# A four-stage vision kernel: the next pair's first normalisation moved into the last attention block, and denominators summed over three key tiles

## The chip, the cores and the metric

The kernel runs on one core of a Trainium2 chip. The metric is device time in microseconds (us) of one execution; before the change it is 9113.98 us, the median of three runs from 9096.83 to 9121.54. One further execution was profiled, and all rows of a trace come from it.

## The reference

The input x has 32 images of 64 channels and 56 x 56 pixels. Four stages follow one another, each with its own small weights:

```
L0: windows of 7 x 7 tokens; LayerNorm over channels; attention with 4 heads of 16 in each window,
    softmax; projection; residual; LayerNorm; MLP 64-128-64 with exact Gelu; residual
L1: 8 x 8 patches split into a 2 x 2 mean (low) and the rest (high); a 1 x 1 convolution, a batch
    normalisation and a leaky ReLU for each; out = upsample(low) + high
L2: of 64 channels the 38 with the largest gate are masked by a 5 x 5 box around their maximum
    and rescaled
L3: full self-attention over N = 56 * 56 = 3136 pixels, queries and keys of 8 channels:
    energy = q . k;  attn = softmax(energy);  out = v . attn + x
```

All of it is float32.

## The kernel before

Two images make a pair and fill the 128 partitions (64 channels each); the 16 pairs follow one another. Every engine has its own program, written by hand in the order in which it runs, and the engines meet by semaphores alone. No scheduler orders anything: a wait at the head of an engine's program holds all that stands behind it.

A pair passes these stages. First comes the normalisation `norm(0)` over 8 strips of 7 rows (392 pixels): TensorE subtracts the channel mean with the matrix `center` (L635), ScalarE squares the result and copies it window by window (L440, L442), TensorE takes the mean of the squares (L640), ScalarE takes logarithm and exponential to get the inverse deviation (L446, L450), VectorE scales (L989, `normalise`). GpSimd meanwhile adds the projection's bias to all of x (L365). Then a loop over strips does the window attention: queries and keys (L656, L661), scores (L683), row maximum, subtraction, sums and inverse on VectorE (L995 to L1017), exponentials on ScalarE (L481), a multiplication by the inverse on GpSimd (L371), transposes, values, projection, residual. A second normalisation (`norm(1)`), the MLP with Gelu (L748, L515, L754), L1 and L2 follow.

L3 has two passes. In the first, chunks of scores (`score_chunk`, L825, 448 columns each) are made only for their row maxima, which VectorE takes (L1175). In the second pass a block is 448 queries against all keys, 7 blocks a pair. A block has 25 steps, one for each tile of 128 keys (the last has 64): TensorE makes the next tile's transposed scores (`scores3`, L847), ScalarE takes the exponential into the ring `p` (L594), TensorE multiplies by the values (`numerators`, L858). For the denominators GpSimd first adds tiles two by two (L408; the odd last tile by L413), and TensorE sums each result over the keys with a matrix of ones (`denominators`, L869); the table `DENS` says in which step. Chunks for later blocks are dealt out over the steps of blocks 0 to 5 by `chunks(b, t)`; block 6 has none. The last denominators of a block wait until step 1 of the next; then VectorE inverts them (L1225, `invert`), TensorE spreads the inverse over the channels (L877, `spread_inverse`), and VectorE scales and adds to y (L1233, L1236, `finish`).

Behind the last block of a pair there is no next block, so its denominators, inverse and spread stand at the end, and the next pair's `norm(0)` behind them on TensorE. Loads of ScalarE's function tables are placed automatically: one where the next function is not in the loaded set.

Of the kernel before, what the change touches and what calls it, by code (L numbers as in the profile page):

```python
# [34 lines left out]
N = H * W  # L35
# [31 lines left out]
RING = 5  # L67
SUMS = TILES // 2
# [4 lines left out]
BOXES = 3  # L73
AHEAD = 2
# [125 lines left out]
def program(nc, a, out, pairs=PAIRS):  # L200

    es = ExitStack()
    with es:
# [43 lines left out]
        hidden, warm = sb("hidden", [64, 1]), sb("warm", [64, 2])  # L247
# [6 lines left out]
        psum2 = sb("psum2", [128, RS, 2, BQ])  # L254
# [10 lines left out]
        s_xb = sem("x_biased")  # L265
# [13 lines left out]
        s_p2s, s_dn, s_sp = map(sem, ("p_pair_sums", "denominator_mm", "inverse_spread"))  # L279
# [47 lines left out]
        ZEROED = 19  # L327
# [89 lines left out]
        def _(act):  # L417

            act.wait_ge(s_fold, 1)
            act.wait_ge(s_w, WEIGHTS_IN)  # L420
            for b, col in enumerate((MG, MB)):
# [4 lines left out]

            for pr in range(pairs):
                def norm(which):
                    n0 = pr * 2 * STRIPS + which * STRIPS
                    for s in range(STRIPS + 1):  # L430
                        if s < STRIPS:
# [3 lines left out]
                            src = ps[:, s % 2, 0:SC]  # L435
                            dst = sq[:, s % 2, :]
# [846 lines left out]
```

## Time and profile before

| | |
|---|---|
| median of the runs | 9113.98 us |
| the profiled execution | 9104.85 us, span 9103.1 us |
| TensorE matmuls busy | 8018.3 us (88%) |
| VectorE busy | 5570.9 us (61%) |
| ScalarE busy | 4965.2 us (55%) |
| GpSimd busy | 3947.5 us (43%) |
| chain that ended last | TensorE 67%, VectorE 15%, ScalarE 7%, GpSimd 5% |

The shares are averages over stages with different limits. The chain of waits is followed back from the last instruction, and TensorE holds two thirds of it. The share of a stage is read from the busy time in its own stretch, and the price of one instruction from the start of one to the start of the next in the timeline, since a matmul's own duration overlaps with its neighbours.

### The profile page before, as it was taken

How to read it: one execution, taken by the hardware profiler on the slowest of the kernel's cores; microseconds unless marked ns; L12 is line 12 of the kernel's file. 1: busy time of each engine (PE TensorE's matmuls, PEld its weight loads, DVE VectorE, ACT ScalarE, POOL GpSimd, SP SyncE). 2: the span in 40 equal slices, each digit the busy share in tenths (PEclk: the TensorE clock that was granted, in tenths of full speed). 3: DMA queues.
4: the chain of work that ended last, by engine and by line, in shares of the span. 5: the costliest groups of instructions: out<-in, count | busy, mean ns of one | idle time of the engine just before them, and what ended most of it. 6: DMA issues, size and time to landing. Idle time of an engine off the chain costs nothing.

```text
span 9103.1 us, 241633 instructions
## 1 busy us (share of the span) xinstructions
PE 8018.3 (88%) x105962; PEld 4130.9 (45%) x105962; DVE 5570.9 (61%) x9800; ACT 4965.2 (55%) x9349; POOL 3947.5 (43%) x2198
## 2 busy tenths in 40 slices
PE   5898988989889898998979989799897988979889
PEld 3444544445434454453544535445354453544534
DVE  3656747567475674755747567475664756657566
ACT  4455554645546555564555645556465564655645
POOL 1452634526345263452624526245262542625436
PEclk9898998989989999998999989889898998989989
DMA  0000000000000000000000000000000000000000
GB/s 12 9 9 8 2 9 9 9 8 2 16 2 9 8 2 16 2 9 8 2 15 2 9 8 2 15 2 9 8 2 15 2 9 8 2 15 2 9 1 9
DMA packets 14555, 67.83 MB, mean 7 GB/s; under 512 B 8672, under 2 KB 9408, under 8 KB 9408
## 3 DMA queue, kind: packets, MB, share of 16 engines
q1 hardware_dynamic: 13504, 52.37, 1.5%
q8 instruction: 836, 13.70, 0.6%
q14 instruction: 215, 1.76, 0.1%
HBM read 26.67 MB, written 25.69 MB: 6 GB/s over the span
## 4 chain that ended last, share of the span: by engine, by line
PE 67%; DVE 15%; ACT 7%; POOL 5%; issue 5%; SPq 1%; POOLq 0%; DMA 0%; ACTq 0%; DVEq 0%
PE ps L858 20%; PE ps L825 11%; PE ps L847 10%; PE ps L869 5%; DVE nm L1175 5%; POOL psum L408 3%; DVE nmax L995 3%; PE ps L754 2%; PE ps L748 2%; PE ps L635 2%; DVE ex L1004 2%; PE ps L640 2%; PE ps L786 2%; PE ps L683 2%; PE ps L656 2%
## 5 line engine op out<-in xcount | busy, mean ns | idle before, releaser
L1175 DVE TENSOR_REDUCE nm<-ps 128x1 f32<-128x448 f32 x5600 | 3326.1, 621 | 1201.3 <-PE ps L825 1180.4
L408 POOL TENSOR_TENSOR psum<-p 128x896 f32<-128x896 f32 x1344 | 2823.5, 2101 | 2192.1 <-ACT p L594 2192.1
L594 ACT ACTIVATE p<-ps 128x448 f32<-128x448 f32 (+1 forms) x5600 | 2734.5, 541 | 1894.2 <-PE ps L847 1839.9
L858 PE MATMUL ps<-p,vt 128*32 128x448 f32 x22400 | 2749.5, 543 | 7.5 <-ACT acc L601 6.0
L825 PE MATMUL ps<-kst,qst 96*32 96x448 bf16 x21952 | 2274.1, 376 | 111.8 <-DVE nm L1175 110.8
L847 PE MATMUL ps<-qst,kst 99*32 99x448 bf16 x21952 | 1717.6, 356 | 13.2 <-ACT qst L582 13.2
L825 PEld LDWEIGHTS ps<-kst,qst 96*32 96x32 bf16 x21952 | 701.1, 96 | 1227.1 <-DVE nm L1175 526.5
L847 PEld LDWEIGHTS ps<-qst,kst 99*32 99x32 bf16 x21952 | 717.5, 97 | 671.0 <-ACT p L594 209.7
L858 PEld LDWEIGHTS ps<-p,vt 128*32 128x32 f32 x22400 | 754.2, 111 | 424.3 <-ACT p L594 75.6
L869 PE MATMUL ps<-psum,ones 128*32 128x224 f32 x10752 | 824.7, 353 | 36.6 <-POOL psum L413 36.6
L371 POOL TENSOR_TENSOR ex<-ex,rden 128x784 f32<-128x784 f32 x256 | 414.4, 1641 | 1007.5 <-DVE rden L1017 1007.5
L869 PEld LDWEIGHTS ps<-psum,ones 128*32 128x32 f32 x10752 | 378.9, 110 | 471.4 <-issue 360.5
L388 POOL TENSOR_TENSOR za<-za,lowy 128x224 f32<-128x224 f32 x224 | 149.2, 686 | 987.3 <-ACT zr L527 987.1
L1225 DVE RECIPROCAL inv<-ps 128x224 f32<-128x224 f32 x112 | 173.7, 1551 | 617.9 <-PE ps L869 617.9
L995 DVE TENSOR_REDUCE nmax<-ps 128x16 f32<-128x784 f32 x256 | 248.3, 970 | 457.4 <-PE ps L683 457.4
L481 ACT ACTIVATE ex<-ex 128x784 f32<-128x784 f32 x256 | 223.5, 873 | 458.6 <-DVE ex L1004 458.6
L786 PE MATMUL ps<-y,wqk 128*96 128x448 f32 x224 | 157.0, 793 | 218.4 <-DVE y L1168 196.4
L694 PE MATMUL ps<-c_ident,ex 128*128 128x128 f32 x2048 | 294.3, 290 | 55.5 <-ACT pt L485 55.5
L683 PE MATMUL ps<-k,q 32*64 32x98 f32 x8192 | 239.5, 270 | 98.1 <-issue 75.3
L398 POOL TENSOR_TENSOR parts<-rest,parts 32x448 bf16<-32x448 f32 x112 | 117.3, 1048 | 438.6 <-ACT parts L555 438.6
L748 PE MATMUL ps<-xc,wfc 128*128 128x392 f32 x512 | 256.8, 592 | 51.1 <-DVE xc L1054 51.1
L515 ACT ACTIVATE hid<-ps,vec 128x392 f32<-128x392 f32 x256 | 148.6, 587 | 261.4 <-PE ps L748 261.2
(187 smaller groups left out, 8436.2 us busy)
## 6 DMA issues: line engine op xcount, KB each, us to landing
x<-in_x SPq DMA_DIRECT2D x16, 1568.0 KB, 6.4
out<-y SPq DMA_DIRECT2D x16, 1568.0 KB, 5.1
vec<-in_qkv_b SPq DMA_DIRECT2D x24, 0.1 KB, 1.5
sel<-in_sel SPq DMA_DIRECT2D x1, 144.0 KB, 2.4
spread<-in_spread SPq DMA_DIRECT2D x1, 128.0 KB, 2.5
wproj<-in_proj_w SPq DMA_DIRECT2D x8, 4.0 KB, 1.7
wfc<-in_fc_w SPq DMA_DIRECT2D x3, 32.0 KB, 2.0
wqk<-in_WqT SPq DMA_DIRECT2D x6, 2.0 KB, 1.9
```

What stands on the lines that cost most here:

```text
L371: nc.gpsimd.tensor_tensor(probs, probs, rden[:, g, :, :].unsqueeze(3).broadcast_to([128, HP, 2 * DUO, T]), ALU.mult).then_inc(s_pn, 1)
L408: nc.gpsimd.tensor_tensor(psum2[:, kk % RS, :, :], p[:, 2 * kk % RING, :, :], p[:, (2 * kk + 1) % RING, :, :], ALU.add).then_inc(s_p2s, 1)
L594: nc.scalar.activation(p[0:m, t % RING, i, :], ps[0:m, score_bank(b, t, i), 0:BQ], ACT.Exp).then_inc(s_p, 1)
L683: last = mm(ps[TP * (w % 2):TP * (w % 2) + TP, h, d * 2 * T:(d + 1) * 2 * T], q[r, w, :], k[r, :, w, :], start=True, stop=True)
L748: mm(ps[:, 4 + u % 2, 0:SC], wfc1[:, u % 2, :], xc[:, s * SC:s * SC + SC], start=True, stop=True).then_inc(s_f1, 1)
L786: mm(ps[0:KP, 0, 0:EC], wqk[:, :], y[:, c * EC:c * EC + EC], start=True, stop=True).then_inc(s_qk, 1)
L825: last = mm(ps[r:r + 32, chunk_bank("chunk", n), 0:EC], qst[0:KP, i, g * MT + r:g * MT + r + 32], kst[0:KP, i, e * EC:e * EC + EC], start= ...
L847: last = mm(ps[r:r + 32, score_bank(b, t, i), 0:BQ], kst[:, i, t * MT + r:t * MT + r + 32], qst[:, i, b * BQ:b * BQ + BQ], start=True, sto ...
L858: last = mm(ps[r:r + 32, 4, 0:BQ], vt[:, t, r:r + 32], p[:, t % RING, r // C, :], start=t == 0, stop=t == TILES - 1)
L869: last = mm(ps[32 * r:32 * r + 32, 5, 0:QD], ones32[:, :], psum2[:, k % RS, r // 2, r % 2 * QD:r % 2 * QD + QD], start=k == 0, stop=k == S ...
L995: v.tensor_reduce(nmax[:, g, :, :], ps[:, 2 * g:2 * g + 2, 0:SC].rearrange("p b (x t) -> p b x t", t=T), X_AXIS, ALU.max, negate=True).the ...
L1175: v.tensor_reduce(nm2[0:m, g, i, e:e + 1], ps[0:m, chunk_bank("chunk", n), 0:EC], X_AXIS, ALU.max).then_inc(s_m, 1)
```

## The change

The change has four parts. The first normalisation of the next pair moves into the last block of the second pass: from step 4 on, every second step holds one centering and one variance matmul between the scores and the numerators. VectorE now does the copy and the square, ScalarE the logarithm and exponential strip by strip, and the matrices have one PSUM bank each. The next pair's first queries, keys and scores stand around the last denominators and the spread of their inverse. GpSimd adds three tiles to one sum, in two dependent additions, so that a block has 8 groups of denominators (and 17 additions) where it had 12 (and 13); the ring `p` grows from 5 to 7 tiles. The function tables are loaded by hand, logarithm and exponential from one set, Gelu from another. Besides, the bias is added to x strip by strip.

On TensorE, in the middle of the last block of a pair. L847 are scores, L858 numerators, L869 denominators. Before:

```order
L847 MATMUL ps<-qst,kst 32x448 x8
L858 MATMUL ps<-p,vt 32x448 x4
L869 MATMUL ps<-psum,ones 32x224 x4
L847 MATMUL ps<-qst,kst 32x448 x8
L858 MATMUL ps<-p,vt 32x448 x4
```

The same place after the change. L896 are scores, L907 numerators, L918 denominators, L661 centering, L668 variance:

```order
L896 MATMUL ps<-qst,kst 32x448 x8
L907 MATMUL ps<-p,vt 32x448 x4
L896 MATMUL ps<-qst,kst 32x448 x8
L661 MATMUL ps<-x,c_center 128x392
L668 MATMUL ps<-sq,c_mean 128x392
L907 MATMUL ps<-p,vt 32x448 x4
L918 MATMUL ps<-psum,ones 32x224 x4
```

Two full-width matmuls have come in between scores and numerators of every second step, and denominators stand in every third step instead of every second.

On TensorE, at the end of the last block and behind it. L877 is the spread, L635 centering, L640 variance, L656 queries, L661 keys, L683 scores of the window attention. Before:

```order
L858 MATMUL ps<-p,vt 32x448 x4
L869 MATMUL ps<-psum,ones 32x224 x4
L877 MATMUL ps<-inv,spread 128x224 x2
L635 MATMUL ps<-x,c_center 128x392 x2
L640 MATMUL ps<-sq,c_mean 128x392
```

After; L907 are the last numerators, L680 queries, L687 keys, L699 scores of the window attention, L926 the spread, L734 values:

```order
L907 MATMUL ps<-p,vt 32x448 x8
L680 MATMUL ps<-xc,wq 128x392
L687 MATMUL ps<-xc,wk 128x392
L918 MATMUL ps<-psum,ones 32x224 x4
L699 MATMUL ps<-k,q 64x98 x16
L926 MATMUL ps<-inv,spread 128x224 x2
L699 MATMUL ps<-k,q 64x98 x16
L734 MATMUL ps<-wv,xc 49x64 x16
```

The sixteen matmuls of the normalisation are gone from behind the spread; queries and keys now stand ahead of the last denominators, and the scores on both sides of the spread.

The diff, cut to its core:

```diff
-RING = 5
-SUMS = TILES // 2
+RING = 7
+SUMS = TILES // 3
+ADDS = 2 * SUMS + 1
...
-DENS = {5: 0, 6: 1} | {2 * k + 3: k for k in range(2, SUMS - 1)}
+DENS = {5: 0} | {3 * k + 4: k for k in range(1, SUMS - 1)}
...
+def slot_of(b, t):
+
+    return (b * TILES + t) % RING
+
+
+def summed(t):
+
+    return ADDS if t == TILES - 1 else t // 3 * 2 + max(t % 3, 1)
+
+
+def norm_step(b, t):
+
+    s, odd = divmod(t - SPREAD - 1, 2)
+    return s if b == BLOCKS - 1 and not odd and 0 <= s <= STRIPS else None
...
-                nc.gpsimd.tensor_tensor(x[:, :], x[:, :], vec[:, PB:PB + 1].broadcast_to([128, N]), ALU.add).then_inc(s_xb, 1)
-
                 for s in range(STRIPS):
+                    xs = x[:, s * SC:s * SC + SC]
+                    nc.gpsimd.tensor_tensor(xs, xs, vec[:, PB:PB + 1].broadcast_to([128, SC]), ALU.add).then_inc(s_xb, 1)
...
+                    u0 = (pr * BLOCKS + b) * ADDS
                     for kk in range(SUMS):
-                        pool.wait_ge(s_p, 2 * (t0 + 2 * kk + 2))
+                        sums = psum3[:, kk % RS, :, :]
+                        pool.wait_ge(s_p, 2 * (t0 + 3 * kk + 2))
                         pool.wait_ge(s_dn, k0 + kk - RS + 1) if b > 0 or kk >= RS else pool.wait_ge(s_dn, k0)
-                        nc.gpsimd.tensor_tensor(psum2[:, kk % RS, :, :], p[:, 2 * kk % RING, :, :], p[:, (2 * kk + 1) % RING, :, :],
-                                                ALU.add).then_inc(s_p2s, 1)
+                        nc.gpsimd.tensor_tensor(sums, p[:, slot_of(b, 3 * kk), :, :], p[:, slot_of(b, 3 * kk + 1), :, :], ALU.add).then_inc(s_p3s, 1)
+                        pool.wait_ge(s_p, 2 * (t0 + 3 * kk + 3))
+                        pool.wait_ge(s_p3s, u0 + 2 * kk + 1)
+                        nc.gpsimd.tensor_tensor(sums, sums, p[:, slot_of(b, 3 * kk + 2), :, :], ALU.add).then_inc(s_p3s, 1)
                     pool.wait_ge(s_p, 2 * (t0 + TILES))
-                    pool.wait_ge(s_p2s, u0 + SUMS)
-                    tail = psum2[0:LAST, (SUMS - 1) % RS, :, :]
-                    nc.gpsimd.tensor_tensor(tail, tail, p[0:LAST, (TILES - 1) % RING, :, :], ALU.add).then_inc(s_p2s, 1)
+                    pool.wait_ge(s_p3s, u0 + 2 * SUMS)
+                    tail = psum3[0:LAST, (SUMS - 1) % RS, :, :]
+                    nc.gpsimd.tensor_tensor(tail, tail, p[0:LAST, slot_of(b, TILES - 1), :, :], ALU.add).then_inc(s_p3s, 1)
...
+            nc.scalar.preload_act_table_set(LN_EXP)
...
+            def rstd_strip(pair, s):
+
+                act.wait_ge(s_var, pair * 2 * STRIPS + s + 1)
+                cs = slice(s * SC, s * SC + SC)
+                nc.scalar.activation(lv[:, cs], ps[:, 7, 0:SC], ACT.Ln, bias=vec[:, EP:EP + 1]).then_inc(s_ln, 1)
+                act.wait_ge(s_ln, pair * 2 * STRIPS + s + 1)
+                nc.scalar.activation(lv[:, cs], lv[:, cs], ACT.Exp, scale=-0.5).then_inc(s_rstd0, 1)
...
+            for s in range(STRIPS):
+                rstd_strip(0, s)
+            queries_out(0, 0)
+            keys_out(0, 0)
...
-                            if which == 0:
-                                src = src.rearrange("p (r w c) -> p w r c", r=WS, c=WS)
-                                dst = dst.rearrange("p (w r c) -> p w r c", r=WS, c=WS)
-                            nc.scalar.activation(dst, src, ACT.Square).then_inc(s_sq, 1)
-                            if which == 0:
-                                nc.scalar.activation(xc[:, s * SC:s * SC + SC].rearrange("p (w r c) -> p w r c", r=WS, c=WS), src,
-                                                     ACT.Copy).then_inc(s_xc, 1)
...
+                norm()
+                nc.scalar.preload_act_table_set(GELU)
...
+                nc.scalar.preload_act_table_set(LN_EXP)
...
-                nc.scalar.activation(warm[:, 1:2], warm[:, 0:1], ACT.Exp)
...
+                        s = norm_step(b, t - 1)
+                        if s is not None and s >= 1 and pr + 1 < pairs:
+                            rstd_strip(pr + 1, s - 1)
                 sums_out(BLOCKS - 1)
+                if pr + 1 < pairs:
+                    queries_out(pr + 1, 0)
+                    keys_out(pr + 1, 0)
...
+            def center_strip(pair, s):
+
+                if s >= 1:
+                    pe.wait_ge(s_sq, pair * 2 * STRIPS + s)
+                else:
+                    pe.wait_ge(s_x, pair * WAITED + WAITED)
+                mm(ps[:, 6, 0:SC], center[:, :], x[:, s * SC:s * SC + SC], start=True, stop=True).then_inc(s_ctr, 1)
+
+            def variance_strip(pair, s):
+
+                pe.wait_ge(s_sq, pair * 2 * STRIPS + s + 1)
+                if s >= 1:
+                    pe.wait_ge(s_ln, pair * 2 * STRIPS + s)
+                mm(ps[:, 7, 0:SC], mean[:, :], sq[:, s % 2, :], start=True, stop=True).then_inc(s_var, 1)
...
-                pe.wait_ge(s_x, pr * WAITED + WAITED)
...
-                norm(0)
...
-                queries(0)
-                keys(0)
                 for s in range(STRIPS + 2):
-                    if s < STRIPS:
-                        scores(s, 0)
+                    if 1 <= s < STRIPS:
+                        scores(pr, s, 0)
                     if s >= 2:
                         project(s - 2)
-                    if s < STRIPS:
-                        scores(s, 1)
+                    if 1 <= s < STRIPS:
+                        scores(pr, s, 1)
...
+                        s = norm_step(b, t)
+                        if s is not None and pr + 1 < pairs:
+                            if s < STRIPS:
+                                center_strip(pr + 1, s)
+                            if s >= 1:
+                                variance_strip(pr + 1, s - 1)
...
+                if pr + 1 < pairs:
+                    queries(pr + 1, 0)
+                    keys(pr + 1, 0)
                 denominators(BLOCKS - 1, SUMS - 1)
+                if pr + 1 < pairs:
+                    pe.wait_ge(s_p, 2 * (pr + 1) * BLOCKS * TILES)
+                    scores(pr + 1, 0, 0)
                 spread_inverse(BLOCKS - 1)
+                if pr + 1 < pairs:
+                    scores(pr + 1, 0, 1)
...
+            def centered(pair, s):
+
+                n1 = pair * 2 * STRIPS + s
+                xs = xc[:, s * SC:s * SC + SC]
+                dve.wait_ge(s_ctr, n1 + 1)
+                by_window = ps[:, 6, 0:SC].rearrange("p (r w c) -> p w r c", r=WS, c=WS)
+                xw = xs.rearrange("p (w r c) -> p w r c", r=WS, c=WS)
+                v.tensor_copy(xw, by_window).then_inc(s_xc, 1)
+                dve.wait_ge(s_xc, n1 + 1)
+                if s >= 2:
+                    dve.wait_ge(s_var, n1 - 1)
+                v.tensor_tensor(sq[:, s % 2, :].rearrange("p (w r c) -> p w r c", r=WS, c=WS), by_window, xw, ALU.mult).then_inc(s_sq, 1)
+
+            def normalise(pair, s):
+
+                cs = slice(s * SC, s * SC + SC)
+                dve.wait_ge(s_rstd0, pair * STRIPS + s + 1)
+                v.tensor_tensor(xc[:, cs], xc[:, cs], lv[:, cs], ALU.mult).then_inc(s_xn, 1)
+
+            def norm_ahead(pair):
+                for s in range(STRIPS + 2):
+                    if s < STRIPS:
+                        centered(pair, s)
+                    if s >= 2:
+                        normalise(pair, s - 2)
+
+            norm_ahead(0)
...
-                    if s + 2 < STRIPS:
-                        normalise(s + 2)
...
+                if pr + 1 < pairs:
+                    norm_ahead(pr + 1)
                 invert(BLOCKS - 1)
                 finish(BLOCKS - 1)
```

## Rows read from the trace of the kernel before

**Rows 1.** Busy time by stretch: start and end, length, then per engine; granted clock

```profile
606.00:640.00 34.00, 33.61 (x480) 14.40 (x472) 2.80 (x3) 23.38 (x49) 26.33 (x14) 1.00 0.01 2
1032.00:1076.00 44.00, 43.96 (x704) 21.94 (x700) 33.63 (x58) 25.86 (x53) 27.21 (x13) 1.00 0.01 2
```

**Rows 2.** Timeline, TensorE in a block with chunks: start, duration, engine, line, operation

```profile
1005.30 0.55 PE L847 MATMUL ps<-qst,kst 99*32 99x448 bf16 x8
...
1005.87 0.93 PE L858 MATMUL ps<-p,vt 128*32 128x448 f32 x8
1006.63 0.36 PE L825 MATMUL ps<-kst,qst 96*32 96x448 bf16 x4
1006.82 0.55 PE L869 MATMUL ps<-psum,ones 128*32 128x224 f32 x8
1007.20 0.55 PE L847 MATMUL ps<-qst,kst 99*32 99x448 bf16 x8
```

**Rows 3.** Timeline, all engines, from the last block to the next pair

```profile
634.94 0.98 ACT L594 ACTIVATE p<-ps 128x448 f32<-128x448 f32 x2 [0.16 <-PE ps L847]
...
638.67 0.93 PE L858 MATMUL ps<-p,vt 128*32 128x448 f32 x8
...
639.78 2.06 POOL L413 TENSOR_TENSOR psum<-psum,p 64x896 f32<-64x896 f32 x1
...
641.89 0.64 PE L869 MATMUL ps<-psum,ones 128*32 128x224 f32 x8 [2.29 <-POOL psum L413]
642.58 1.56 DVE L1225 RECIPROCAL inv<-ps 128x224 f32<-128x224 f32 x1 [29.65 <-PE ps L869]
644.20 1.86 PE L877 MATMUL ps<-inv,spread 128*128 128x224 f32 x4 [1.66 <-DVE inv L1225]
...
646.15 0.62 DVE L1233 TENSOR_TENSOR rs<-acc,ps 128x448 f32<-128x448 f32 x1 [2.01 <-PE ps L877]
...
669.82 0.97 DVE L995 TENSOR_REDUCE nmax<-ps 128x16 f32<-128x784 f32 x1 [5.25 <-PE ps L683]
```

**Rows 4.** Timeline, TensorE in the first normalisation

```profile
655.33 0.82 PE L635 MATMUL ps<-x,c_center 128*128 128x392 f32 x2
...
655.99 0.82 PE L640 MATMUL ps<-sq,c_mean 128*128 128x392 f32 x2
```

**Rows 5.** Timeline, TensorE around a spread inside the last block

```profile
609.64 0.96 PE L858 MATMUL ps<-p,vt 128*32 128x448 f32 x8
...
610.53 1.02 PE L877 MATMUL ps<-inv,spread 128*128 128x224 f32 x4
611.49 0.56 PE L847 MATMUL ps<-qst,kst 99*32 99x448 bf16 x8
```

**Rows 6.** Timeline, GpSimd's last two sums of a block

```profile
602.63 2.11 POOL L408 TENSOR_TENSOR psum<-p 128x896 f32<-128x896 f32 x1 [1.12 <-ACT p L594]
...
604.88 2.09 POOL L413 TENSOR_TENSOR psum<-psum,p 64x896 f32<-64x896 f32 x1
```

**Rows 7.** Timeline, the strip loop with a scaling beside GpSimd, and without

```profile
686.91 3.32 POOL L371 TENSOR_TENSOR ex<-ex,rden 128x784 f32<-128x784 f32 x2 [8.66 <-DVE rden L1017]
...
687.87 0.99 DVE L989 TENSOR_TENSOR xc<-xc,lv 128x392 f32<-128x392 f32 x1
...
749.53 3.00 POOL L371 TENSOR_TENSOR ex<-ex,rden 128x784 f32<-128x784 f32 x2 [7.37 <-DVE rden L1017]
```

**Rows 8.** Timeline, ScalarE in the second normalisation and behind the last Gelu

```profile
772.76 1.28 ACT L450 ACT_TABLE_LOAD   x1
774.06 2.91 ACT L450 ACTIVATE lv<-lv 128x392 f32<-128x392 f32 x2
...
804.65 0.68 ACT L520 ACTIVATE lowy<-ps,bnv 128x392 f32<-128x392 f32 x1 [1.82 <-PE ps L759]
```

**Rows 9.** Timeline, the first pair's first centering and first row maximum

```profile
77.72 2.98 PE L635 MATMUL ps<-x,c_center 128*128 128x392 f32 x4 [1.75 <-DVE bna L978]
...
101.66 0.97 DVE L995 TENSOR_REDUCE nmax<-ps 128x16 f32<-128x784 f32 x1 [5.06 <-PE ps L683]
```

More of the change, by code:

```diff
@@ new lines, in flat, with queries, keys @@
+            def flat(w):
+                return w[:, :, :, :].rearrange("p h i d -> p (h i d)")
+            def queries(pair, s):
+                pe.wait_ge(s_xn, pair * STRIPS + s + 1)
+                if s >= 1:
+                    pe.wait_ge(s_v, pair * STRIPS + s)
+                else:
+                    pe.wait_ge(s_sq, pair * 2 * STRIPS + STRIPS)
+                mm(ps[:, 6, 0:SC], flat(wq), xc[:, s * SC:s * SC + SC], start=True, stop=True).then_inc(s_qmm, 1)
+            def keys(pair, s):
+                if s >= 2:
+                    pe.wait_ge(s_pt, half_strip(pair, s - 2, 1) + 1)
+                elif s == 0:
+                    pe.wait_ge(s_ln, pair * 2 * STRIPS + STRIPS)
+                mm(ps[:, 4 if s else 7, 0:SC], flat(wk), xc[:, s * SC:s * SC + SC], start=True, stop=True).then_inc(s_kmm, 1)
@@ new lines, in scores @@
+            def scores(pair, s, g):
+                if g == 0:
+                    pe.wait_ge(s_q, pair * STRIPS + s + 1)
+                    pe.wait_ge(s_k, pair * STRIPS + s + 1)
+                if s >= 1:
+                    pe.wait_ge(s_sub, half_strip(pair, s - 1, g) + 1)
+                for w in range(WIN):
+                    for h in (2 * g, 2 * g + 1):
+                        r, d = slice(HB * h, HB * h + HB), w // 2
+                        last = mm(ps[TP * (w % 2):TP * (w % 2) + TP, h, d * 2 * T:(d + 1) * 2 * T], q[r, w, :], k[r, :, w, :],
+                                  start=True, stop=True)
+                last.then_inc(s_s, 1)
@@ L627, in _, with norm @@
+            for s in range(STRIPS):
+                center_strip(0, s)
+                variance_strip(0, s)
+            queries(0, 0)
+            keys(0, 0)
+            for g in range(HP):
+                scores(0, 0, g)
             for pr in range(pairs):
-                def norm(which):
-                    n0 = pr * 2 * STRIPS + which * STRIPS
+                def norm():
+                    n0 = pr * 2 * STRIPS + STRIPS
                     for s in range(STRIPS + 1):
@@ L671, in values @@
                     last.then_inc(s_vmm, 1)
-                def scores(s, g):
-                    if g == 0:
-                        pe.wait_ge(s_q, pr * STRIPS + s + 1)
-                        pe.wait_ge(s_k, pr * STRIPS + s + 1)
-                    if s >= 1:
-                        pe.wait_ge(s_sub, half_strip(pr, s - 1, g) + 1)
-                    for w in range(WIN):
-                        for h in (2 * g, 2 * g + 1):
-                            r, d = slice(HB * h, HB * h + HB), w // 2
-                            last = mm(ps[TP * (w % 2):TP * (w % 2) + TP, h, d * 2 * T:(d + 1) * 2 * T], q[r, w, :], k[r, :, w, :],
-                                      start=True, stop=True)
-                    last.then_inc(s_s, 1)
                 def transposes(s, g):
@@ L733, in _ @@
                     if s + 1 < STRIPS:
-                        queries(s + 1)
-                        keys(s + 1)
+                        queries(pr, s + 1)
+                        keys(pr, s + 1)
                     if 1 <= s <= STRIPS:
@@ L857, in numerators @@
                     for r in range(0, 2 * C, 32):
-                        last = mm(ps[r:r + 32, 4, 0:BQ], vt[:, t, r:r + 32], p[:, t % RING, r // C, :],
+                        last = mm(ps[r:r + 32, 4, 0:BQ], vt[:, t, r:r + 32], p[:, slot_of(b, t), r // C, :],
                                   start=t == 0, stop=t == TILES - 1)
```

87 lines of the change are left out of this document (31 added, 56 removed).

## The prediction

> **What bounds the kernel now.** I read the busy stretches first [rows 1]: one block of the second pass with score chunks in it (1032 to 1076 us) and the last block of a pair, which has none (606 to 640 us). TensorE is busy 43.96 of 44 us in the first and 33.61 of 34 us in the second, at a granted clock of 1.00; VectorE, ScalarE and GpSimd all have room. So a block is as long as TensorE's queue, and every matmul taken from it shortens the block. The timeline of TensorE inside a block [rows 2] gives the price of each piece from one start to the next: numerators 0.76 us (1005.87 to 1006.63), chunk 0.19, denominators 0.38 (1006.82 to 1007.20). A step without denominators is 1.52 us (1005.30 to 1006.82), one with them 1.90.
>
> Then the seam between two pairs [rows 3]. The last numerators start at 638.67 us and take 0.76, so they end at 639.43. The first row maximum of the next pair starts at 669.82. These 30.4 us belong to no block, and in them TensorE works through what the change moves and waits for the rest: 2.29 us for GpSimd's last sum, then for the reciprocal, later for the normalisation.
>
> **The change part by part.**
>
> Denominators. A block has 12 groups of them before and 8 after, so 4 x 0.38 = 1.52 us leave TensorE's queue. In the six blocks that have chunks and all 16 pairs that is 16 x 6 x 1.52 = 145.9 us; in the last block, for the 15 pairs that are followed by another, 15 x 1.52 = 22.8. This holds only if GpSimd keeps up. It has 17 additions in a block instead of 13. One takes 2.1 us, and the dependent one starts 0.15 us later [rows 6], so 2.25 us each. Three tiles take TensorE 2 x 1.52 + 1.90 = 4.94 us and GpSimd 4.5: it has 9% to spare. A sum is asked for two steps after its last tile (over 3 us) and is ready 2.25 us after it. The fourth addition at a block's end is covered by four tiles against three additions (6.75 us). Bounds: 0 (GpSimd or VectorE paces the block) and the full 1.52; I take the full one, since the pieces stand back to back [rows 2].
>
> The seam after the change. On TensorE the queue behind the last numerators is: queries, keys, last denominators, half of the scores, spread, other half. GpSimd must now add tiles 21 and 22, then 23, then 24. Tile 22's weights are there at 634.94 + 0.98 = 635.92 [rows 3], so three additions end at about 642.6 where the last sum is used at 641.89 today: 0.7 us later. Queries and keys lie inside that wait, the first half of the scores inside the reciprocal. From there I keep today's distances: denominators to reciprocal 0.69, reciprocal and its hand-over 1.62 (642.58 to 644.20), spread to `rs` 1.95, and 0.65 each for `rs` and the addition to `y` behind it (0.62 and a hand-over). VectorE's next instruction is the first maximum: 642.6 + 0.69 + 1.62 + 1.95 + 0.65 + 0.65 = 648.2 instead of 669.82. That is 21.65 us at each of 15 seams, 324.8 us. Behind the waiting denominators nothing is queued on TensorE but work of this chain; behind `rs` on VectorE stands the whole next pair, which is why the chain is counted to its end. Bounds: 19 if the scores come late, 23 if GpSimd's last sums are no later than today.
>
> The normalisation inside the last block. It is no longer in the seam, but TensorE pays for it in a block that is full. A centering or variance matmul follows the one before by 0.66 us [rows 4]. Seven steps get two of them and two steps get one. A full-width pair between narrow ones costs more than its stream [rows 5]: from numerators at 609.64 to scores at 611.49 are 1.85 us; less 0.76 for the numerators, 1.09. The spread streams 448 columns in all, at the rate of 392 in 0.66 [rows 4] 0.75 us, so changing over costs about 0.35. The sum is 7 x (1.31 + 0.35) + 2 x (0.66 + 0.35) = 13.6 us, times 15 = 204.6. Bounds: 10.5 if the change of width costs nothing, 16.2 if each of the 16 pays it. I take 13.6, since the two stand next to each other. The last block becomes 33.6 - 1.5 + 13.6 = 45.7 us.
>
> What follows a strip fits in two steps (now about 4.2 us): on VectorE, which is busy 2.80 of 34 us there [rows 1], a copy and a multiplication; on ScalarE, busy 23.38 us, another logarithm and exponential, put at 0.6 us each (a tile's exponentials are 0.98 for two [rows 3]): 8 x 1.2 = 9.6 more, 33 us in 45.7. TensorE asks for the square of a strip two steps later, so I cost this at nothing. If that cover went, it would be rival A.
>
> One rule of the Trainium skill speaks against this part. A scaling of a strip reads two tiles of SBUF. When it meets a GpSimd multiplication today it takes 0.99 us, and the GpSimd pair takes 3.32; in the last strips, where there is none, the pair takes 3.00 [rows 7]. So it adds 0.32 us to GpSimd, and eight of them would make its last block 17 x 2.25 + 2.6 = 40.9 us. The Trainium skill (SBUF — State Buffer, "Who interferes with whom") says that a VectorE instruction with two SBUF inputs contends with a GpSimd instruction that reads SBUF and that the later one is blocked fully. The trace agrees in kind. By the rule a late scaling waits for a whole addition, and GpSimd for a whole scaling; the estimate by it is some 43 us for GpSimd's block, still under 45.7. It changes what a cheaper insertion could give: below 43 us GpSimd would be the bound.
>
> ScalarE's tables. In the second normalisation a load of 1.28 us stands between the last logarithm and the exponential for which everything waits [rows 8]; with both functions in one set it goes: 16 x 1.28 = 20.5 us. The load for the Gelu stays where it was. The one that is put behind the last Gelu has 1.82 us of idle time in front of `lowy` [rows 8] to hide in; uncovered it would give back 16 x 1.28. The Trainium skill (ScalarE: Activation LUTs, "What ACT_TABLE_LOAD costs") puts a drain of 1.38 us on top, 2.66 us for a switch. Here the exponentials start at 774.06, 0.02 us behind the load, so no drain shows; by the page the term would be 42.6 and the time 8783.
>
> The bias on x in eight pieces goes to GpSimd in the strip loop, where it is idle 7 to 8 us a strip [rows 7]: nothing. The scaling that leaves VectorE's strip loop stood in front of an idle time: nothing, bounds 0 and 0.42 us a strip (rival C).
>
> Once only. The first pair has nothing to hide in (77.72 to 101.66, 24 us [rows 9]). With one bank per matrix a strip takes two matmuls (1.31), copy and multiplication (about 1.15, by `rs` [rows 3]) and hand-overs (0.3), 2.75 us; eight of them 22 and then some 5.5 to the maximum, 27.5; at a lower clock more. Bounds 0 and 15, I take 6. The last pair's last block has no normalisation to stretch it, so GpSimd's 17 x 2.25 = 38.3 us bound it: from 606.97, the end of the sum before [rows 6], to 645.3 instead of 641.89, 3.4 us.
>
> **The sum**: 145.9 + 22.8 + 324.8 + 20.5 - 204.6 - 6 - 3.4 = 300.0. The profiled execution took 9104.85 us (span 9103.1), 9 below the median of the runs, 9113.98, and inside their spread. 9104.85 - 300 = 8805.
>
> **Rivals.**
>
> A. The seam's gain is eaten in the last block. TensorE runs its queue in order, so if a centering matmul has to wait for the square of the strip before, the whole block stands. For: one bank for each of the two matrices, and three engines in the loop. Against: two steps between them, VectorE nearly empty. Price: if copy and multiplication (1.4 us with hand-overs) lie bare at all eight strips, 15 x 8 x 1.4 = 168, and the time is 8973.
>
> B. The denominators give nothing, because in the blocks with chunks VectorE's row maxima or GpSimd's chained additions pace the step. For: GpSimd has only 9% to spare, and VectorE is at 33.63 of 44 us [rows 1]. Against: steps of 1.52 us without denominators run today [rows 2]. Price: all 145.9, the time is 8951.
>
> C. More is won: the strip loop gets shorter by what the scaling held. Price: 16 x 8 x 0.42 = 54, 8751. Against: VectorE idles behind it.
>
> D. On the other side: GpSimd becomes the bound of every block. Place: its 17 chained additions. To lose all 300 us over 112 blocks, a block must be 2.7 us longer than in the forecast's 43, so 45.7 / 17 = 2.69 us an addition with its hand-over, against 2.25. From 2.53 it decides the length; at 2.8 a block is 47.6 and the time about 9300. Against: VectorE's maxima read PSUM, and beside them today's additions show 2.1.
>
> **How the numbers follow.** Forecast 62 in 100 (its own range 8750 to 8860, from the bounds of insertion and seam), A 13, B 11, C 8, D 4, A and B together 2 (8805 + 168 + 146 = 9119, no change). A and B would more often be partial than whole: at half price they give 8889 and 8878. The range 8740 to 8920 holds the forecast, C, and half of A and B; it leaves out some 18. A measurement of this kernel tells 0.3%, 27 us, from no change. Faster: 62 + 13 + 11 + 8 = 94; within 0.3%: 2; slower: 4.
>
> **What would show it.** The denominators' matmuls number 56 groups a pair instead of 84, and steps in a block run 1.52, 1.52, 1.90 with TensorE at 99%. The last block is 44 to 47 us with centering and variance in it, and no TensorE wait for `sq` over some tenths. From the last numerators to the first maximum are 8 to 10 us. Two table loads a pair remain. I am wrong if TensorE idles before the centering matmuls (A), if GpSimd shows no idle time in the blocks with chunks (B or D), or if the distance at the seam stays over 12 us.

## The result and the profile after the change

The changed kernel takes 8998.08 us, median of 4 runs (8984.01 to 8998.5); the kernel before took 9114.06 beside it. The ratio is 0.9872, 95% interval 0.9855 to 0.9889: faster by 1.3%, 193 us slower than the forecast of 8805 and above its range. The profiled execution took 8984.01 us (span 8982.2).

Where the time went is counted in stages of the two traces, summed over the 16 pairs. A block runs from one copy of its numerators on ScalarE (L623) to the next, block 0 from the first exponential.

| stage | before, us | after, us | difference | forecast |
|---|---|---|---|---|
| blocks 0 to 5 | 4269.8 | 4341.4 | +71.6 | -145.9 |
| last block | 552.5 | 735.1 | +182.6 | -22.8 + 204.6 + 3.4 = +185.2 |
| last copy to next pair's first row maximum, 15 seams | 445.2 | 121.3 | -323.9 | -324.8 |
| first row maximum to the second normalisation's first scaling | 1678.9 | 1655.1 | -23.8 | -20.5 |
| start to first row maximum of pair 0 | 101.7 | 111.0 | +9.3 | +6 |
| first pass over the maxima (from GpSimd's first box product of L2 to the first exponential) | 1079.2 | 1041.5 | -37.7 | none |

These rows sum to -121.9; the profiled times differ by -120.8, as the end of the last pair behind its block (+1.4) and the stages between are not in the table. One row has the wrong sign: blocks 0 to 5 have a third fewer denominators and are longer. The busy stretches of the same two kinds of block as in [rows 1], in the trace after (columns as there):

```profile
1000.00:1044.00 44.00, 42.25 (x666) 20.00 (x662) 34.95 (x58) 25.40 (x53) 35.16 (x18) 1.00 0.01 2
1160.00:1206.00 46.00, 45.41 (x484) 18.85 (x480) 18.22 (x27) 32.80 (x66) 33.91 (x17) 1.00 0.01 2
```

In the block with chunks TensorE is no longer full: 1.75 us idle in 44, where it was 0.04. GpSimd is busy for 35.16 of these 44 us, and nowhere in blocks 0 to 5 does TensorE wait for one of its sums. The page's group of the chunk matmuls names what it waits for, first before, then after (busy, mean ns of one, then the idle time ahead of the group and its releaser):

```profile
L825 PE MATMUL ps<-kst,qst 96*32 96x448 bf16 x21952 | 2274.1, 376 | 111.8 <-DVE nm L1175 110.8
```

```profile
L874 PE MATMUL ps<-kst,qst 96*32 96x448 bf16 x21952 | 2264.2, 374 | 247.9 <-DVE nm L1253 246.4
```

The chunks wait for a bank that VectorE's row maxima (`nm`) free, 136 us more than before. The steps tell where. From the numerators of one tile to those of the next (median over the pairs), steps are 1.52 without and 1.90 with denominators, in both kernels, as [rows 2] said. From step 20 on they differ: step 20 is 1.52 us before and 3.34 after in blocks 2 and 4 (block 5: step 21, 1.78 and 4.24). The timeline around one such place, VectorE, then GpSimd, then TensorE (start, duration, instruction, idle time ahead of it):

```profile
1014.12 0.63 DVE L1253 TENSOR_REDUCE nm<-ps 128x1 f32<-128x448 f32 x1 [0.32 <-PE ps L874]
1014.66 0.19 DVE L1292 TENSOR_REDUCE nm<-nm 128x6 f32<-128x42 f32 x1
1014.88 1.20 DVE L1293 CAST nmp<-nm 128x6 bf16<-128x6 f32 x1
1016.11 0.17 DVE L1294 TENSOR_TENSOR nr<-nm,nmp 128x6 f32<-128x6 f32 x1
1016.31 2.02 DVE L1295 CAST nmp<-nr 128x6 bf16<-128x6 f32 x1
1018.36 0.17 DVE L1296 TENSOR_TENSOR nr<-nr,nmp 128x6 f32<-128x6 f32 x1
1018.56 0.18 DVE L1297 CAST nmp<-nr 128x6 bf16<-128x6 f32 x1
1018.64 2.74 DVE L1253 TENSOR_REDUCE nm<-ps 128x1 f32<-128x448 f32 x5
...
1013.93 2.11 POOL L427 TENSOR_TENSOR psum<-p 128x896 f32<-128x896 f32 x1 [0.59 <-ACT p L616]
1016.18 2.11 POOL L430 TENSOR_TENSOR psum<-psum,p 128x896 f32<-128x896 f32 x1
...
1019.31 0.37 PE L874 MATMUL ps<-kst,qst 96*32 96x448 bf16 x4 [1.64 <-DVE nm L1253]
```

L1292 to L1297 are the shift chain, the six instructions of `maxima_parts` that split the next block's maxima into three bf16 parts, once a block. Two casts of six columns take 1.20 and 2.02 us, and each ends with a GpSimd addition (1013.93 + 2.11 = 1016.04; 1016.18 + 2.11 = 1018.29). Behind them stand the row maxima, and behind those TensorE. The same casts over both whole traces (ns minimum/median/maximum), before and after:

```profile
L1215 DVE CAST nmp<-nm x112: 178/1051/1356, 335.7 to 9047.5; 128x8 bf16<-128x8 f32 x64, 128x6 bf16<-128x6 f32 x48
L1217 DVE CAST nmp<-nr x112: 177/179/186, 336.2 to 9048.8; 128x8 bf16<-128x8 f32 x64, 128x6 bf16<-128x6 f32 x48
```

```profile
L1293 DVE CAST nmp<-nm x112: 178/1055/1353, 331.0 to 8920.5; 128x8 bf16<-128x8 f32 x64, 128x6 bf16<-128x6 f32 x48
L1295 DVE CAST nmp<-nr x112: 178/2000/2020, 331.4 to 8921.9; 128x8 bf16<-128x8 f32 x64, 128x6 bf16<-128x6 f32 x48
```

Before, the first cast waited too, but then GpSimd paused and the rest got through; after, the dependent addition starts 0.14 us behind the first and catches the second cast. The chain, from its first cast to its last, takes 3.2 to 3.9 us in blocks 0 to 4 and 5.5 in block 5, where a subtraction waits as well; before, it took 1.4 to 2.0.

The seam, to be set beside [rows 3]:

```profile
650.51 0.96 PE L907 MATMUL ps<-p,vt 128*32 128x448 f32 x8 [0.20 <-ACT p L616]
651.40 0.93 PE L680 MATMUL ps<-xc,wq 128*128 128x392 f32 x2
652.35 2.07 POOL L434 TENSOR_TENSOR psum<-psum,p 64x896 f32<-64x896 f32 x1
654.47 0.58 PE L918 MATMUL ps<-psum,ones 128*32 128x224 f32 x8 [1.49 <-POOL psum L434]
655.12 1.56 DVE L1303 RECIPROCAL inv<-ps 128x224 f32<-128x224 f32 x1 [7.72 <-PE ps L918]
656.74 1.86 PE L926 MATMUL ps<-inv,spread 128*128 128x224 f32 x4 [0.85 <-DVE inv L1303]
658.69 0.62 DVE L1311 TENSOR_TENSOR rs<-acc,ps 128x448 f32<-128x448 f32 x1 [2.01 <-PE ps L926]
659.35 0.62 DVE L1314 TENSOR_TENSOR y<-rs,y 128x448 f32<-128x448 f32 x1
659.89 0.97 DVE L1077 TENSOR_REDUCE nmax<-ps 128x16 f32<-128x784 f32 x1
```

The last numerators end at 650.51 + 0.76 = 651.27 and the first maximum starts 8.62 us later, where it was 30.4. On ScalarE, the end of the second normalisation and the Gelu, to be set beside [rows 8]:

```profile
762.82 2.91 ACT L491 ACTIVATE lv<-lv 128x392 f32<-128x392 f32 x2
765.75 1.28 ACT L532 ACT_TABLE_LOAD   x1
767.04 1.06 ACT L537 ACTIVATE hid<-ps,vec 128x392 f32<-128x392 f32 x2
```

No load stands ahead of the exponentials any more; that for the Gelu stayed.

### The profile page after: what moved, and what is told of

Its sections match the earlier page's. It is cut to its first block, busy times and chain, and to the rows that moved or that the text cites. A ratio compares the mean times of both kernels' runs of the same rounds, so it can differ in the third digit from the quotient of the medians.

```text
span 8982.2 us, 235456 instructions
## 1 busy us (share of the span) xinstructions
PE 7829.1 (87%) x102378; PEld 3907.0 (43%) x102378; DVE 5908.5 (66%) x10040; ACT 4812.7 (54%) x9108; POOL 4874.7 (54%) x2757
## 4 chain that ended last, share of the span: by engine, by line
PE 67%; DVE 19%; ACT 7%; issue 4%; POOL 2%; SPq 1%; DMA 0%; POOLq 0%; DVEq 0%; ACTq 0%
PE ps L907 21%; PE ps L896 11%; PE ps L874 11%; DVE nm L1253 6%; PE ps L918 3%; DVE nmax L1077 2%; PE ps L803 2%; PE ps L797 2%; DVE nmp L1295 2%; DVE ex L1086 2%; PE ps L835 1%; ACT vh L498 1%; PE ps L699 1%; PE ps L757 1%; PE ps L926 1%
## 5 line engine op out<-in xcount | busy, mean ns | idle before, releaser
L907 PE MATMUL ps<-p,vt 128*32 128x448 f32 x22400 | 2766.1, 545 | 11.1 <-ACT acc L623 6.3
L427 POOL TENSOR_TENSOR psum<-p 128x896 f32<-128x896 f32 x896 | 1878.7, 2097 | 1122.7 <-ACT p L616 1122.6
L430 POOL TENSOR_TENSOR psum<-psum,p 128x896 f32<-128x896 f32 x896 | 1894.7, 2115 | 380.3 <-ACT p L616 283.9
L896 PE MATMUL ps<-qst,kst 99*32 99x448 bf16 x21952 | 1730.5, 357 | 13.2 <-ACT qst L604 13.2
L874 PEld LDWEIGHTS ps<-kst,qst 96*32 96x32 bf16 x21952 | 664.5, 96 | 1396.1 <-DVE nm L1253 765.3
L896 PEld LDWEIGHTS ps<-qst,kst 99*32 99x32 bf16 x21952 | 703.4, 97 | 755.4 <-ACT p L616 257.2
L907 PEld LDWEIGHTS ps<-p,vt 128*32 128x32 f32 x22400 | 744.5, 111 | 485.2 <-ACT p L616 130.3
L389 POOL TENSOR_TENSOR ex<-ex,rden 128x784 f32<-128x784 f32 x256 | 383.0, 1518 | 920.0 <-DVE rden L1099 920.0
L918 PE MATMUL ps<-psum,ones 128*32 128x224 f32 x7168 | 531.4, 353 | 27.2 <-POOL psum L434 25.9
L918 PEld LDWEIGHTS ps<-psum,ones 128*32 128x32 f32 x7168 | 242.6, 110 | 353.6 <-issue 264.8
L699 PE MATMUL ps<-k,q 32*64 32x98 f32 x8192 | 244.6, 266 | 76.5 <-issue 75.1
L604 ACT ACTIVATE qst<-ps 3x512 bf16<-3x512 f32 (+2 forms) x224 | 111.1, 531 | 366.2 <-PE ps L886 366.2
```

Source lines behind the costliest of these rows:

```text
L389: nc.gpsimd.tensor_tensor(probs, probs, rden[:, g, :, :].unsqueeze(3).broadcast_to([128, HP, 2 * DUO, T]), ALU.mult).then_inc(s_pn, 1)
L427: nc.gpsimd.tensor_tensor(sums, p[:, slot_of(b, 3 * kk), :, :], p[:, slot_of(b, 3 * kk + 1), :, :], ALU.add).then_inc(s_p3s, 1)
L430: nc.gpsimd.tensor_tensor(sums, sums, p[:, slot_of(b, 3 * kk + 2), :, :], ALU.add).then_inc(s_p3s, 1)
L699: last = mm(ps[TP * (w % 2):TP * (w % 2) + TP, h, d * 2 * T:(d + 1) * 2 * T], q[r, w, :], k[r, :, w, :], start=True, stop=True)
L874: last = mm(ps[r:r + 32, chunk_bank("chunk", n), 0:EC], qst[0:KP, i, g * MT + r:g * MT + r + 32], kst[0:KP, i, e * EC:e * EC + EC], start= ...
L896: last = mm(ps[r:r + 32, score_bank(b, t, i), 0:BQ], kst[:, i, t * MT + r:t * MT + r + 32], qst[:, i, b * BQ:b * BQ + BQ], start=True, sto ...
```

## The experiments

**Theory 1**: GpSimd's additions lock VectorE's casts and two-input instructions of the shift chain out; with additions back to back the chain takes over 3 us, and TensorE waits. **Rival 2**: VectorE's row maxima pace the block, GpSimd has nothing to do with it. **Rival 3**: the sums come late for the denominators. The kernel before took 9127.6 us beside E1 to E4, 9124.6 beside E5 to E7 and 9104.1 beside E8; the ratios are to these.

**E1, hold one sum until the chain is through** (on the changed kernel):

```diff
 # GpSimd, ahead of the first addition of group kk
+if kk == 6 and b + 1 < BLOCKS:
+    pool.wait_ge(s_nmp, pr * BLOCKS + b + 2)
```

> The changed kernel; in the six blocks that have score chunks, GpSimd holds its sum of tiles 18 and 19 until VectorE's shift chain of the next block is through. Nothing is left out of the computation. Theory 1 (the chain's casts are locked out by GpSimd's additions, which now stand back to back): step 20 falls from 3.3 us to about 1.5 to 1.9, so a block is 1.4 to 1.8 us shorter; 96 blocks give 135 to 175 us, less what the late sum costs, so 8820 to 8880 us. Rival 2 (VectorE's row maxima pace the block, GpSimd doesn't matter): step 20 keeps 3.3 us and the time stays 8998 or rises. Rival 3 (the sums come late for the denominators): holding a sum makes it worse, above 9000.

Measured: 8817.08 us (8800.87 to 8834.89), ratio to before 0.9674 (0.9649 to 0.9699). Step 20 of block 2 is 1.52 us, the block 42.61 instead of 44.48. The chain's first two casts over the whole trace, GpSimd's waits (us in total, times, longest), and a block with chunks:

```profile
L1295 DVE CAST nmp<-nm x112: 173/178/184, 329.6 to 8738.5; 128x8 bf16<-128x8 f32 x64, 128x6 bf16<-128x6 f32 x48
L1297 DVE CAST nmp<-nr x112: 176/179/185, 330.0 to 8738.9; 128x8 bf16<-128x8 f32 x64, 128x6 bf16<-128x6 f32 x48
```

```profile
POOL psum L429 <- DVE nmp L1299: 272.0, 96, 3.3
```

```profile
1000.00:1044.00 44.00, 43.98 (x694) 20.93 (x690) 34.22 (x61) 26.57 (x56) 36.94 (x18) 1.00 0.01 2
```

This is 3 us below the range that was expected. No cast waits any more (the chain takes 1.0 us), GpSimd waits 272.0 / 96 = 2.8 us a block instead, and TensorE is full. Making GpSimd wait made the kernel 2% faster: rivals 2 and 3 fall for these blocks.

**E2, the change without the sums of three** (sums of two tiles, 12 groups; all else as changed):

```diff
-SUMS = TILES // 3
-ADDS = 2 * SUMS + 1
+SUMS = TILES // 2
+ADDS = SUMS + 1
...
```

> The changed kernel with the old sums of two tiles: 12 groups of denominators in a block instead of 8, 13 additions of GpSimd instead of 17. All else of the change stays. Theory 1: the blocks with chunks fall back to 44.03 us although TensorE has four groups more, so 72 us less than with the sums of three; the last block grows by some 1.5 us (15 x 1.5 = 23); 8930 to 8960 us, faster than the changed kernel. The forecast's term for the denominators: 8998 + 146 + 23 = about 9167. Rival 2 (VectorE paces the block with either sums): 8998 within 10, or slower by the 23 of the last block.

Measured: 8922.61 us (8913.3 to 8941.14), ratio 0.9779 (0.9757 to 0.9802), 7 us below the range that was expected. Blocks 0 to 5 sum to 4273.8 us, as before the change (4269.8), the last block to 751.3, the seams to 107.3. So with more matmuls in TensorE's queue the kernel is some 75 to 85 us faster than the changed one (by the medians, and by the ratios to before): the sums of three were a loss, the rest of the change a gain of about 205.

**E3, one addition more in the kernel before**:

```diff
...
+if kk == 9 and b + 1 < BLOCKS:
+    nc.gpsimd.tensor_tensor(spare[:, :], lv[:, 0:2 * BQ], lv[:, 0:2 * BQ], ALU.add)
```

> The kernel before with one more addition on GpSimd (2.1 us, into a tile that nobody reads) right behind its sum of tiles 18 and 19 in the six blocks with chunks. TensorE's work is the same. Theory 1: the addition covers the time of the shift chain, whose casts wait for it; step 20 or 21 grows by 1 to 1.8 us, 96 blocks, so 9210 to 9290 us. Rivals 2 and 3: GpSimd has 13 additions of some 2.1 us in a block of 44 us, a fourteenth costs nothing: 9114 within 15 us.

Measured: 9500.16 us (9485.27 to 9518.74), ratio 1.0423 (1.0397 to 1.0449). The sign is theory 1's, the size over twice the most I had put (373 us, where 9290 would have been 176): step 20 of block 2 went from 1.52 to 4.90 and step 21 from 2.36 to 3.39. The chain's second to fourth instruction in this trace:

```profile
L1218 DVE CAST nmp<-nm x112: 178/1055/1367, 326.8 to 9423.5; 128x8 bf16<-128x8 f32 x64, 128x6 bf16<-128x6 f32 x48
L1219 DVE TENSOR_TENSOR nr<-nm,nmp x112: 166/1591/1597, 327.0 to 9424.6; 128x8 f32<-128x8 f32 x64, 128x6 f32<-128x6 f32 x48
L1220 DVE CAST nmp<-nr x112: 178/2007/2014, 327.2 to 9426.2; 128x8 bf16<-128x8 f32 x64, 128x6 bf16<-128x6 f32 x48
```

I had counted one blocked instruction; three in a row were, a subtraction among them, 1.06 + 1.59 + 2.01 us, in all 96 chains that run beside additions. TensorE's wait for the row maxima went from 110.8 us to 360.3. One addition more, which reads one operand twice and takes 1.7 us, lengthens the block by 4.4 us (44.03 to 48.43).

**E4, the sums of three alone in the kernel before**:

```diff
-RING = 5
-SUMS = TILES // 2
+RING = 7
+SUMS = TILES // 3
+ADDS = 2 * SUMS + 1
...
```

> The kernel before with the sums of three tiles alone (8 groups of denominators, 17 additions); the seam, the normalisation and the tables stay as before. Theory 1: blocks 0 to 5 are longer by some 70 us in all, the last block is shorter by at most 1.5 us in 16 pairs (24), unless GpSimd's 17 additions bound it (then up to 3.4 x 16 = 54 longer): 9150 to 9240 us. The forecast's terms: 9114 - 146 = 8968, and between 24 less and 54 more for the last block: 8945 to 9020. Rival 2: 9114 to 9170.

Measured: 9166.58 us (9153.4 to 9171.64), ratio 1.0044 (1.0026 to 1.0062): slower. Blocks 0 to 5 sum to 4342.6, the changed kernel's 4341.4 within 2 us: what went wrong there comes from this part alone. The last block is 35.5 us (34.53 before) and the seam 31.3 (29.5): without the normalisation in it GpSimd's 17 additions stand end to end there, for 36.8 us.

**E5, the chain one step earlier, nothing held** (on the changed kernel; the maxima are dealt to fit):

```diff
-DONE, SHIFTS = 19, 21
+DONE, SHIFTS = 18, 21
 # in the list of knots
+(slot(0, DONE), needed(1)),
```

> The changed kernel with VectorE's shift chain one step earlier (behind step 17 instead of 18; the row maxima are dealt so that they are there). GpSimd's additions, their number and order stay, nothing is held. Theory 1 (an addition that runs beside the chain locks its casts and subtractions out): the chain falls on another place in GpSimd's rhythm, at the end of an addition and in GpSimd's idle 0.6 us, so fewer of its five two-port steps meet an addition; steps 19 to 21 lose 0.5 to 1.8 us of the stall, 8830 to 8950 us. Rival 2 (VectorE paces the block, so that work asked for earlier is later still): 8998 or above.

Measured: 8911.23 us (8905.87 to 8929.64), ratio 0.978 (0.9746 to 0.9814). Inside the expectation, but by luck. The blocks have both signs: blocks 2 to 4 fall from 44.48 to 43.5 and block 5 from 43.66 to 40.42, while block 1 rises from 45.29 to 48.14 and block 0 from 47.98 to 51.54. In block 1 of the second pair (VectorE, then GpSimd):

```profile
966.88 0.18 DVE L1293 CAST nmp<-nm 128x8 bf16<-128x8 f32 x1
967.10 2.00 DVE L1294 TENSOR_TENSOR nr<-nm,nmp 128x8 f32<-128x8 f32 x1
969.14 0.18 DVE L1295 CAST nmp<-nr 128x8 bf16<-128x8 f32 x1
969.36 1.95 DVE L1296 TENSOR_TENSOR nr<-nr,nmp 128x8 f32<-128x8 f32 x1
...
966.97 2.11 POOL L427 TENSOR_TENSOR psum<-p 128x896 f32<-128x896 f32 x1 [0.75 <-ACT p L616]
969.22 2.07 POOL L430 TENSOR_TENSOR psum<-psum,p 128x896 f32<-128x896 f32 x1
```

Now the casts slip into the gaps and the two subtractions meet an addition each. So it is in the chains of blocks 0 and 1 in all 16 pairs (4.64 us from first cast to last); in blocks 2 to 5 the second subtraction alone waits (2.8 to 2.9 us). What the chain costs is a matter of where it falls in GpSimd's rhythm. Blocks 0 to 5 together are 25 us shorter than in the changed kernel; 42 us more of the difference between the two traces stand in the first passes, which the edit does not touch (last section).

**E6, E5 with the hold of E1**; the diff is the sum of the two.

> As the kernel with the held sum (8817), with the chain one step earlier as well, so that the hold is shorter. Theory 1: the chain is free as there (every cast 0.18 us), GpSimd waits some 1.3 us instead of 2.8, and its sums at the end of block 5 come 1.4 us earlier: step 1 of the last block falls from 2.56 towards 1.51, worth up to 15 us; 8800 to 8820. If the chain starts before the addition ahead of the hold ends: step 19 or 20 up to 0.9 us longer, 8820 to 8900.

Measured: 8773.71 us (8737.5 to 8802.79), ratio 0.9609 (0.9568 to 0.9651), below the range that was expected. Against E5, which differs by the hold alone, 137 us; in the traces blocks 0 to 5 are 204 us shorter, and first passes 95 us longer. The wait of GpSimd in the second pair's block 2:

```profile
1005.53 2.12 POOL L429 TENSOR_TENSOR psum<-p 128x896 f32<-128x896 f32 x1 [1.11 <-DVE nmp L1299]
```

The hold is 1.1 us here and 131.3 / 96 = 1.4 on average, where 1.3 was expected, but step 1 of the last block stayed at 2.48 us (2.56 in E1): block 5 got shorter as well (40.42 instead of 41.87), so GpSimd is as late as before. The gain came there and in block 0 (45.01 instead of 45.86), not where I had put it: in block 5 of E1 TensorE had waited 17.0 / 16 = 1.1 us for the held sum, and here it does not. Blocks 0 to 5 sum to 4111.9 us.

**E7, the casts as reductions** (on the changed kernel):

```diff
-link(v.tensor_copy(nmp[:, g, :, 0], nm[:, g, :]))
+link(v.tensor_reduce(nmp[:, g, :, 0], nm2[:, g, :, :], X_AXIS, ALU.max, negate=True))
...
-link(v.tensor_copy(nmp[:, g, :, 1], nr[:, 0, g, :]))
+link(v.tensor_reduce(nmp[:, g, :, 1], nr[:, 0, g, :, :], X_AXIS, ALU.max))
...
-v.tensor_copy(nmp[:, g, :, 2], nr[:, 1, g, :]).then_inc(s_nmp, 1)
+v.tensor_reduce(nmp[:, g, :, 2], nr[:, 1, g, :, :], X_AXIS, ALU.max).then_inc(s_nmp, 1)
```

> The changed kernel with the three casts of the shift chain done as maxima over an axis of one (the first one straight from the chunk maxima); the two subtractions, which read two tiles of SBUF, stay, and so does GpSimd. If casts alone can be locked out: the chain takes 1.3 us, step 20 falls from 3.34 to 1.5 to 1.9, 8830 to 8870 us. If an instruction with two inputs in SBUF is locked out too (the Trainium skill, SBUF - State Buffer, Who interferes with whom): the reductions take 0.2 us, the subtractions take over the wait, one of them up to 2.1 us where it was 0.17, and the time stays within 30 us of 8998.

Measured: 8895.62 us (8874.87 to 8902.21), ratio 0.9759 (0.9726 to 0.9791). The chain:

```profile
L1293 DVE TENSOR_REDUCE nmp<-nm x112: 199/214/222, 329.0 to 8814.2; 128x8 bf16<-128x56 f32 x64, 128x6 bf16<-128x42 f32 x48
L1294 DVE TENSOR_TENSOR nr<-nm,nmp x112: 167/809/1103, 329.2 to 8814.4; 128x8 f32<-128x8 f32 x64, 128x6 f32<-128x6 f32 x48
L1295 DVE TENSOR_REDUCE nmp<-nr x112: 166/170/175, 329.4 to 8815.3; 128x8 bf16<-128x8 f32 x64, 128x6 bf16<-128x6 f32 x48
L1296 DVE TENSOR_TENSOR nr<-nr,nmp x112: 167/1993/2018, 329.6 to 8815.5; 128x8 f32<-128x8 f32 x64, 128x6 f32<-128x6 f32 x48
L1297 DVE TENSOR_REDUCE nmp<-nr x112: 167/168/173, 329.8 to 8817.5; 128x8 bf16<-128x8 f32 x64, 128x6 bf16<-128x6 f32 x48
```

The wait went over to the subtractions (0.81 and 1.99 us, where the casts had 1.06 and 2.00), and no reduction waits. So the lock goes by the form of the instruction: casts and subtractions with two inputs in SBUF wait, reductions do not. The Trainium skill (SBUF — State Buffer, "Who interferes with whom") says that a cast can contend with GpSimd, that an instruction with two SBUF inputs does so with a GpSimd instruction that reads SBUF, and that `tensor_reduce` never does on this chip. The trace agrees: 112 of the chain's reductions lie wholly within an addition and take 0.17 to 0.22 us as elsewhere. In all ten traces every cast or subtraction of the chain that took over 0.3 us ends 0.02 to 0.05 us behind the end of an addition, and none of the others lies wholly within one. The time missed the 30 us I had allowed, by 72. In the profiled runs blocks 0 to 5 are 63.6 us shorter than the changed kernel's, half of it (16 x 2.03) in block 5, where step 21 is 2.21 instead of 4.24, and the first passes are 42 us shorter, which this edit does not explain (last section).

**E8, E6 without the hold in block 5**: `b + 2 < BLOCKS` instead of `b + 1 < BLOCKS`.

> As the kernel with the earlier chain and the held sum (8774), but without the hold in block 5, where the chain one step earlier already came through without a stall (block 5 was 40.42 us with and without the hold) while step 1 of the last block was 1.85 us without it and 2.48 with it. Theory 1: blocks 0 to 4 as there, block 5 at 40.4, step 1 of the last block 1.85: 16 x 0.63 = 10 us less, some 8765; it can hardly be told from 8774 by the time, but by the stages. Rival: the hold in block 5 was needed, block 5 back over 42 us, 8800 or more.

Measured: 8794.85 us (8767.37 to 8826.64), ratio 0.9664 (0.9642 to 0.9687). The stages are as expected (block 5 40.42 us, step 1 of the last block 1.87, that block 46.97 instead of 47.58), the total cannot show it: it is 21 us above E6 where 10 below was expected, and the two intervals overlap. The expectation had it wrong that the chain comes through block 5 without a stall: in 15 of 16 pairs its second subtraction waits there, 1.95 us, and TensorE does not wait for it. E6 and E8 both beat the changed kernel (0.9855 to 0.9889) by over 2%.

## Why the prediction was wrong

Point by point, by its own steps:

- **The denominators in blocks 0 to 5 failed.** The term was 145.9 us of gain and was 71.6 of loss, an error of 217.5 us. The matmuls did leave TensorE's queue, and the price of 0.38 us a group was right. TensorE was busy 42.25 of 44 us there (96%), not 99%. What failed is the sentence "This holds only if GpSimd keeps up" with "it has 9% to spare": GpSimd kept up, and its additions, back to back, were the cost: they shut the shift chain out (E1, E3, E4). I had weighed the lock for the scalings of a strip [rows 7] and not asked which other instructions of VectorE have such a form. The chain's casts have, and stand at the one place in a block where everything on VectorE queues behind them.
- **Its lower bound failed too.** "Bounds: 0" had no reason that excluded a loss. Rival B had the right place (VectorE and GpSimd take the gain away), but as engines that pace the block, and its price stopped at nothing gained. E1 shows that neither paces it.
- With the chain free the term is about there: E6's blocks 0 to 5 are 157.8 us shorter than before, E1's 120.1, against 145.9. In blocks 1 to 4 E6 gains 1.26 to 1.46 us against the term's 1.52; blocks 0 and 5 gain 2.40 and 1.88, more than the denominators can give, so stalls of the kernel before went with it (step 21 of block 0 was 3.70 us and is 2.05).
- **The last block held**: +182.6 us against +185.2; the block went from 34.53 to 46.64 us, 12.1 longer as worked out (45.7 less 33.6). Rival A did not come. Two small misses cancel in it: the insertion lengthens the steps by 13.1 us, not 13.6, and the last two steps are 0.4 us longer.
- **The seam held**: 8.62 us after the last numerators' end in the rows above, 8.75 worked out. GpSimd's last sum ends at 654.42, 3.15 us after that end, where 3.2 was put.
- **The tables held**: 23.8 us in the stage, 20.5 worked out from one load of 1.28. The 42.6 us by the Trainium skill (ScalarE: Activation LUTs, "What ACT_TABLE_LOAD costs") did not show: by the rows above the Gelu starts 0.01 us after the load.
- **The first pair** cost 9.3 us, not 6, inside its bounds. The last pair cost 2.3 us (0.9 in its block, 1.4 behind it), not 3.4: two additions of GpSimd take 4.3 us, not 2 x 2.25, since the next independent one follows the dependent one without a gap.
- **Not in the sum**: the first passes, 37.7 us in favour of the changed kernel; no run shows a part of the change at work there (last section), and without them it would have missed the forecast by more.

With the measured terms in place of the forecast ones: 8805 + 217.5 - 2.6 + 0.9 - 3.3 + 3.3 - 37.7 = 8983, and the profiled execution took 8984. The first pair's and the second normalisation's misses happen to cancel.

What stays open: E5's chains meet two additions in blocks 0 and 1 and one in the others; why they start at another point of GpSimd's rhythm there was not tested. The old sums of two tiles with a hold for the chain were not run, so what the sums of three are worth beside those is not shown. A chain that keeps its intermediate values in PSUM, so that no instruction of it has two inputs in SBUF, was not tried, since scores, chunks, numerators and denominators hold all eight PSUM banks at that time.

## What to carry to other kernels

Before work is put into an engine's idle time, list what runs beside it on other engines and could be shut out by it: here a 0.18 us cast of six columns became 2.0 us, and 4 x 0.38 us of saved matmuls a block were lost to it. The warning stood in the trace of before, in the spread between the shortest and the median of a short instruction (178 and 1051 ns). Where a short dependent chain meets a train of long ones, hold the train for the chain (1.4 to 2.8 us a block of an engine that had room). Shifting the chain alone made two of six blocks longer (E5).

## What the runs showed of the hardware that I had not expected

An instruction that waits for such a lock waits to the end of the addition, however small it is, and when the next addition is ready 0.14 us later, the chain gets one short instruction through before it is shut out again, and none where the addition follows without a gap (E3); three such instructions took 4.7 us in a row there.

The first pass over the maxima has one of two lengths in most pairs, some 62.3 and 73 us, and which one a pair gets differs from trace to trace. In the trace after, pair 0 and pair 5 (the column with 0.78 and 0.57 is the granted clock):

```profile
272.00:334.00 62.00, 47.14 (x328) 19.47 (x332) 43.00 (x78) 24.76 (x51) 14.58 (x14) 0.78 0.00 1
3026.00:3099.00 73.00, 59.48 (x324) 22.83 (x324) 43.65 (x79) 24.52 (x51) 14.48 (x14) 0.57 0.00 0
```

The work is the same, and TensorE runs nearly all of the second at the lower of its two levels (1.2 of 2.4 GHz). In both it was busy for 8.19 us of the stretch of 10 us before they part (from 282 and from 3036), at 0.96 and 0.99; in the next 10 us the granted clock was 0.87 and 0.50. Long passes were 7 of 16 before, 4 after, none in E5 and E7, 9 in E6. Each costs 11 us, so the traces of E5 and E6 differ by 95 us in this stage alone, and a difference of two totals below some 100 us says little without its stages. The clock also moves between executions of one kernel: the four of E6 go from 8737.5 us at a mean granted clock of 0.941 to 8802.79 at 0.930. What decides it, and whether the kernel has a part in it, was not tested.
